# Adding half of the expert results to the output with accumulating HBM-to-HBM DMAs in place of SBUF adds

**Profile.** The page is one execution under the profiler, slowest core; times in us unless marked ns, Lnnn a source line. Parts: engine busy times, 40 slices in busy tenths (PEclk is TensorE's granted clock), DMA queues, the critical chain, the costliest instruction groups (busy, mean ns, idle before and its releaser), DMA issues.

```text
span 510.4 us, 9599 instructions
## 1 busy us (share of the span) xinstructions
PE 415.5 (81%) x2323; PEld 298.9 (59%) x2324; DVE 313.2 (61%) x1104; ACT 239.5 (47%) x484; POOL 200.7 (39%) x220
## 2 busy tenths in 40 slices
PE   3768879698788897888621999999999999999930
PEld 1446556566456565666620677777777777777730
DVE  5658679778458966776462355555555555555463
ACT  2346374456456463574111455555555555555520
POOL 5023126386183247387553033333333333333330
PEclk9787999669699998988555799999999999999975
DMA  4301110020001102000113211111111111116019
GB/s 122 103 2 41 42 44 21 22 63 22 1 31 53 41 13 81 22 22 27 38 33 95 53 50 46 42 50 43 50 44 45 47 41 52 40 46 186 19 53 277
DMA packets 40131, 27.08 MB, mean 53 GB/s; under 512 B 5967, under 2 KB 37010, under 8 KB 40098
## 3 DMA queue, kind: packets, MB, share of 16 engines
q1 hardware_dynamic: 30402, 15.57, 11.6%
q0 software_dynamic: 4320, 8.47, 5.2%
q10 hardware_dynamic: 5376, 2.63, 1.8%
HBM read 15.47 MB, written 11.61 MB: 53 GB/s over the span
## 4 chain that ended last, share of the span: by engine, by line
PE 66%; DVE 12%; issue 7%; POOL 5%; ACT 4%; DMA 3%; SPq 1%; DVEq 0%; POOLq 0%; ACTq 0%
PE pv L1076 8%; PE st L1066 4%; PE st L1091 4%; PE wk L948 4%; PE wk L1091 4%; PE wk L1037 4%; PE st L1063 4%; PE st L1065 3%; PE st L1064 3%; PE pv L1077 3%; POOL dispatched_rows L502 3%; PE pv L930 3%; PE wk L963 2%; DVE mpart L722 2%; PE st L986 2%
## 5 line engine op out<-in xcount | busy, mean ns | idle before, releaser
L512 POOL DMA_INDIRECT expert_results<-w_raw,goes_to x71 | 70.0, 986 | 148.6 <-DVE w_raw L870 143.5
L502 POOL DMA_INDIRECT dispatched_rows<-rows,slot x64 | 67.6, 1056 | 49.0 <-DVE slot L817 33.1
L1076 PE MATMUL pv<-w2p,k_hl 128*128 x284 | 74.8, 341 | 0.3 <-DVE p_hi L880 0.3
L571 ACT ACTIVATE prob<-st 128x512 f32<-128x512 f32 (+1 forms) x80 | 42.7, 533 | 65.5 <-PE st L987 38.5
L1077 PE MATMUL pv<-w2p,p_hi 128*128 x284 | 62.9, 221 | 0.0
L605 ACT ACTIVATE prob<-st 128x512 f32<-128x512 f32 x71 | 42.5, 598 | 39.0 <-PE st L1066 39.0
L870 DVE SCALAR_TENSOR_TENSOR w_raw<-pv,weight,w_raw 128x128 f32<-128x128 f32 x71 | 24.9, 351 | 55.9 <-ACT w_raw L611 55.8
L1076 PEld LDWEIGHTS pv<-w2p,k_hl 128*128 128x128 f32 x284 | 57.2, 202 | 1.0 <-issue 0.9
L1077 PEld LDWEIGHTS pv<-w2p,p_hi 128*128 128x128 f32 x284 | 54.3, 191 | 0.0
L722 DVE TENSOR_REDUCE mpart<-wk 128x1 f32<-128x512 f32 (+2 forms) x80 | 46.9, 605 | 7.7 <-PE wk L966 5.9
L611 ACT ACTIVATE w_raw<-pv,weight 128x128 f32<-128x128 f32 x71 | 26.1, 367 | 49.0 <-PE pv L1078 49.0
(11 more groups left out here) (179 smaller groups left out, 925.5 us busy)
## 6 DMA issues: line engine op xcount, KB each, us to landing
rows<-dispatched_rows SPq DMA_DIRECT2D x71, 65.0 KB, 1.9
w_raw<-in_L_ffn_w_dram SPq DMA_DIRECT2D x16, 256.0 KB, 3.0
xs_<-in_L_attn_x_dram SPq DMA_DIRECT2D x8, 256.0 KB, 5.4
out_dram<-xs_ ACTq DMA_DIRECT2D x8, 256.0 KB, 4.3
expert_results<-w_raw,goes_to POOLq DMA_INDIRECT x71, 2.3
dispatched_rows<-rows,slot POOLq DMA_INDIRECT x64, 2.3
xn<-expert_results SPq DMA_DIRECT2D x4, 256.0 KB, 5.1
rows<-expert_results SPq DMA_DIRECT2D x4, 256.0 KB, 5.7
```

What stands on the lines that cost most here:

```text
L502: g.indirect_dma_start(out=disp, out_offset=bass.IndirectOffsetOnAxis(ap=slot[:, r, k, n:n + 1], axis=0), in_=rows[:, r, n, k, :], in_offs ...
L512: g.indirect_dma_start(out=ys, out_offset=bass.IndirectOffsetOnAxis(ap=goes_to[:, u:u + 1], axis=0), in_=y[:, u, :], in_offset=None, bound ...
L571: a.activation(prob[:, s % PB, 0:width], st[s % BR][:, 0:width], ACT.Exp, scale=SCALE).then_inc(probs_ready, 1)
L1076: t_.matmul(pv[k % 2][:, 0:2 * D], hi, w.rearrange("p a i d -> p (a i d)"), start=(c == 0), stop=False)
```

**Starting point.**

| | us |
|---|---|
| median of 3 runs | 517.01 |
| range | 514.77 to 524.30 |
| profiled execution, its own time | 512.55 |
| span of its profile | 510.4 |

**Reference program.**

```python
x = x + _L0_attn_ref(_layernorm(x), w_qkv, w_out, b_out)
xf = _layernorm(x).reshape(-1, 128)
top_w, top_idx = top_k(xf @ gate_w, 2);  top_w = softmax(top_w)
combine = zeros((t, 8)).at[arange(t)[:, None], top_idx].add(top_w)
h = gelu(einsum('td,edf->tef', xf, w1) + b1, approximate=False)
y = einsum('tef,efd->ted', h, w2) + b2
x = x + einsum('ted,te->td', y, combine)
```

**Change tried.** The higher half is no longer loaded to SBUF. The sync engine stores each group of `xs_` once the lower half has been added to it. When all eight stores have landed and every scatter has, GpSimd's queue starts eight DMAs that read the higher half in HBM and add it to the output in HBM.

```diff
-        lower, higher = halves[0:NG], halves[NG:] + halves[0:2]
+        lower = halves[0:NG]
...
-            for u in range(UN):
-                sp.wait_ge(y_sent[u], 16 * (ROUNDS if u < LAST else ROUNDS - 1))
             for G in range(NG):
-                if G >= NG - 2:
-                    sp.wait_ge(lower_added, G - NG + 3)
-                sp.dma_start(higher[G], results(1, G)).then_inc(higher_in[G], 16)
+                sp.wait_ge(lower_added, G + 1)
+                sp.dma_start(of[G * GQ:(G + 1) * GQ, :].rearrange("(t p) d -> p t d", p=P),
+                             xs_[:, G * GT:(G + 1) * GT, :]).then_inc(lower_stored, 16)
...
             expert_rounds(pool, step)
 
+            pool.wait_ge(lower_stored, 16 * NG)
+            for u in range(UN):
+                pool.wait_ge(y_sent[u], 16 * (ROUNDS if u < LAST else ROUNDS - 1))
+            for G in range(NG):
+                g.dma_start(of[G * GQ:(G + 1) * GQ, :].rearrange("(p t) d -> p (t d)", p=P),
+                            ys[T + G * GQ:T + (G + 1) * GQ, :].rearrange("(p t) d -> p (t d)", p=P),
+                            accum_op=ALU.add, max_dma_last_dim=2048).then_inc(higher_added, 16)
+            pool.wait_ge(higher_added, 16 * NG)
...
-            for G in range(NG):
-                act.wait_ge(out_ready, G + 1)
-                act.dma_start(of[G * GQ:(G + 1) * GQ, :].rearrange("(t p) d -> p t d", p=P),
-                              xs_[:, G * GT:(G + 1) * GT, :]).then_inc(stored, 16)
-            act.wait_ge(stored, 16 * NG)
...
-            for parts, arrived, done in ((lower, lower_in, lower_added), (higher, higher_in, out_ready)):
-                for G in range(NG):
-                    tiles = slice(G * GT, (G + 1) * GT)
-                    dve.wait_ge(arrived[G], 16)
-                    if done is out_ready:
-                        dve.wait_ge(lower_added, G + 1)
-                    v.tensor_tensor(xs_[:, tiles], xs_[:, tiles], parts[G], ALU.add).then_inc(done, 1)
+            for G in range(NG):
+                tiles = slice(G * GT, (G + 1) * GT)
+                dve.wait_ge(lower_in[G], 16)
+                v.tensor_tensor(xs_[:, tiles], xs_[:, tiles], lower[G], ALU.add).then_inc(lower_added, 1)
```

More of the change, by code:

```diff
@@ L299, in preln_attention_moe @@
         lower_in = [sem(f"lower_in{G}") for G in range(NG)]
-        higher_in = [sem(f"higher_in{G}") for G in range(NG)]
+        lower_stored, higher_added = sem("lower_stored"), sem("higher_added")
         lower_added = sem("lower_added")
-        out_ready, stored = sem("out_ready"), sem("stored")
         block = ctx.enter_context(nc.Block())
```

**Effect.** The edit cost 3.1% of the run time.

| | before | after |
|---|---|---|
| median, same chip | 516.57 us (10 runs) | 531.61 us (10 runs) |
| ratio | 1 | 1.031, 95% interval 1.026 to 1.0359 |
| profiled execution, its own time | 512.55 us | 526.44 us |
| span of its profile | 510.4 us | 524.7 us |

What follows compares the result with a forecast made beforehand. The tail was taken as DMA-bound: stores landed at 499.8 us plus 15.8 us of accumulates (12.2 + 1.3 + 2.3) end the span at 515.6, 5.2 us later; the median goes from 517.0 to 522 us, range 515 to 534.

Steps and rivals of the forecast that it cites:

- VectorE's higher adds are hidden: In the tail, VectorE's eight higher adds of about 0.69 us hide behind DMA transfers; removing them gives nothing by itself.
- The stores start with the last lower adds: In the tail, stores no longer wait for the higher half, can start near 491.2 us and are landed near 499.8.
- two passes of 2.1 MB: Accumulating DMAs after the stores: estimated 12.2 us at 345 GB/s, plus 1.3 first issue and 2.3 landing, 15.8 us.
- The barrier: Between stores and accumulates: no accumulating DMA starts before the last store lands, near 499.8 us; before, loads and stores overlapped.
- The span ends at 499.8 + 15.8 = 515.6 us: End of the kernel: last store landed at 499.8 us plus 15.8 us of accumulates, 5.2 us later than before.
- forecast +5.2 us: End of the span: predicted at 515.6 us in place of 510.4, 5.2 us later than before.
- The way to over 2% slower: In the accumulates, read, add and write at half rate: 24.4 us for 12.2, time about 534 us; chance 0.30 for that outcome.
- within 2%: Whole kernel: the outcome class holding the predicted median of about 522 us, 1% slower; chance 0.66.

**Why the prediction missed: a closing drain behind the last transfer.**

The main cause of the 3.1% is GpSimd's closing DRAIN, the instruction with which its program ends. The tail, from the start of the last scatter to the end of the span, grew from 19.1 to 30.5 us in the profiles. Of these 11.4 us, 7.2 are this drain, which nothing hides any more, and 4.2 are longer transfers. The page does not count a drain as busy, so it shows only as a stretch at the end with nothing in it. Before the change GpSimd was done with its last scatter, and its drain of 8.02 us ran from 491.1 to 499.1 us beside the loads and stores, 11 us ahead of the end. The change gives GpSimd the last work of the kernel and a wait for it, so the drain, now 7.18 us, starts at 517.3 us, after the last transfer. With a second drain put where GpSimd idles anyway, the closing one fell to 0.71 us and the kernel took 521.56 us, 1.0123 of the time before (1.0059 to 1.0187), where the changed kernel beside it took 528.99 us, 1.0282. With nothing but a wait of GpSimd for the last store added to the kernel before, the loss appeared without any accumulating DMA: 1.0101 (1.0038 to 1.0164), and a drain of 6.53 us behind the last store.

Point by point:

- *VectorE's higher adds are hidden, so taking them away gives nothing.* Nothing speaks against it: in the kernel before the 16 DMA engines were busy for 0.97 of the 14.8 us up to the last packet and VectorE for 5.99 us, and without the adds the time up to the last packet grew from 18.4 to 22.6 us. No run took the adds away alone.
- *The stores start with the last lower adds and have all landed 8.5 us after the last scatter's start (499.8 less 491.3).* It held within 0.6 us: GpSimd's first accumulating issue, which waits for all of them, came 9.06 us after it.
- *The accumulates are priced at two passes of 2.1 MB, 12.2 us, plus 1.3 us for the first issue and 2.3 us of landing: 15.8 us.* Somewhat too much: from the first issue, 503.22, to the last packet, 516.75, are 13.5 us, and the bulk ran at 201 GB/s of results. Two passes at 345 GB/s would be 172 GB/s. The addition has a price, as assumed: with the same bytes copied and not added the stretch was 9.5 us, at 311 GB/s.
- *The barrier, the wait of all accumulates for all stores, is what the change adds.* It is there, but at most some 0.8 us could be had back: with the sync engine waiting for the accumulates in GpSimd's place, the tail was 27.5 us, and 27.1 us when each accumulate also waited for its own group's store only (23.36 and 22.53 us up to the last packet).
- *"The span ends at 499.8 + 15.8 = 515.6 us".* This step failed. It let the span end with the last landing and put GpSimd's close at nothing. The landing came earlier against the last scatter than forecast (22.6 us, not 24.3), and then 7.9 us followed in which GpSimd drained and woke the others. In place of the forecast +5.2 us, the profile had +4.2 up to the last packet and +7.2 behind it.
- *The way to over 2% slower: read, add and write at half the assumed rate, 534 us.* The time came close to it, 531.61 us and inside the range of 515 to 534, but by luck, for another reason. The accumulates ran faster than assumed, not at half the rate. No chance was given to an engine that closes late, and so "within 2%" had 0.66.

Left open: the tail of the profiles explains 11.4 us, while the medians differ by 15.0 us, and a repeat of the changed kernel (tail 30.8 us again) gave 1.0282, with 11.9 us at the low end of its interval. In the other kernels the growth of the tail and the ratio agree within the intervals: +6.6 us and 1.0123 with a second drain, +8.0 and 1.0158 without the barrier, +5.5 and 1.0101 with one wait added to the kernel before, +8.4 and 1.0129 with the sync engine waiting (the last with the widest interval). Three of these four have the changed kernel's code ahead of the tail, which speaks against a slowing there by the change, but their intervals are as wide as what is missing. The stages ahead of the tail end between 491.1 and 496.7 us in the profiles, whatever the kernel (494.16 and 491.11 us in the two of the changed kernel, 491.32 before), and the profiled executions of the changed kernel are among its shorter ones (526.44 and 523.66 us), so the remaining 3 to 4 us could be drift of those stages or a longer end in the longer runs. No run here tells these apart.

**What to carry to other kernels.**

Ask of a change not only when the last byte lands, but which engine works last and what it still has to close: an engine whose close is long should finish early. Where GpSimd has queued many DMAs and must also issue the last ones, a drain in one of its idle stretches pays for the earlier ones out of sight; idle time without a drain does not (16 us of it left a drain of 6.53 us). Here the early drain took back over half of the loss. The accumulating DMAs still did not win, since they move more over the same 16 DMA engines that already set the tail (13.71 MB written to HBM by the profile's page in place of 11.61).

Compare the end of the span with the last DMA packet and the last busy instruction: an empty stretch behind both, here 7.9 us, was the sign of such a close.

**What the runs showed of the hardware.**

- With its 135 indirect DMAs and the rest of its work behind it, GpSimd's drain took 6.53 us from the end of its last DMA instruction (or from its own start, where that came later) in three traces without an accumulating DMA behind it: in the kernel before, in the kernel before with a wait added, and as the early drain. With the eight accumulating DMAs behind it as well it took 7.18 us, also in three. Behind the early drain the closing one took 0.71 us, and at the start of the kernel before, ahead of all work, a drain of GpSimd took 0.17 us. Of the other engines' closing drains in the kernel before, the sync engine's lasted 0.13, TensorE's 0.71, VectorE's 0.73 (with its last add in hand) and ScalarE's 0.01 us. Which part of GpSimd's work the time is for was not tried.
- Started with its own queue's transfers in flight, the drain ended 3.9 to 4.0 us after their last packet, once with adding and once with copying DMAs (520.89 against 516.95; 516.03 against 512.07), and 11.4 and 9.2 us after the last issue. With only the end of the accumulates in flight, where the barrier was left out, it took the 7.18 us from the last issue (514.57 to 521.75) and ended 4.3 us after the last packet.
- Accumulating from HBM to HBM moved 201 GB/s of results, copying 311 GB/s, each on one core with no other queue busy. The eight accumulating DMAs were issued in 6.87 us, the eight copies in 4.25 us.
